# The last three steps of each macaron half in an order of their own, and the mixer's small tables spread over other steps

### What is the reference?

```python
def _layer(x, wqkv, qs, ksc, wo, lg, lb, w1, b1, w2, b2):
    h = shift_token(x)                     # second half of the features comes from the token before
    q, k, v = to_heads of split(h @ wqkv, 3)
    q, k = rotary_xpos(l2norm(q) * qs, l2norm(k) * ksc)
    x = x + local_attention(q, k, v) @ wo  # windows of 64, each with the one before it
    h = layernorm(shift_token(x)) * lg + lb
    a, g = split(h @ w1 + b1, 2)
    return x + (a * gelu(g)) @ w2 + b2

def mixer(x):                              # _L0_attn_ref
    x, z = split(in_proj_w @ x, 2)
    x = silu(causal_conv4(x) + conv_b)
    K = 2 * real(sum_n C * dB * exp(dt * A * ell))   # A, C complex, 16 terms for each channel
    x = causal_convolution(x, K) + D_skip * x
    return out_proj_w @ (x * silu(z))

x = x + 0.5 * ffn(layernorm(x))            # ffn: _layer twice (DEPTH = 2)
x = x + mixer(layernorm(x))
x = x + 0.5 * ffn(layernorm(x))
```

### What was edited?

In both halves the pipeline loop now ends after step 33, and what followed is written out for each engine. There the attention of the last tile is interleaved with the blocks of the chunk before the last one, the last tile's division on VectorE comes before the gate products, and the norm of the last chunk is centred in another bank before the down projection. The first half's last up projection moves from the mixer into this part; the two gate (z) units that the mixer had first are now among its last. The 20 power operations run in steps 1 to 8 (before: 3 to 13), the sines follow step 9's GELUs (before: step 13's), the exponential runs in step 10, the product with it is cut in two for steps 11 and 12, and the coefficients and the convolution weights take steps 13, 14, 16 and 17. The loads of the mixer's parameters are issued earlier.

```diff
-PIECE_OPS = {k: 3 if k % 4 == 1 else 1 for k in range(18, 34)}
+PIECE_OPS = {k: 3 if k % 4 == 1 else 1 for k in range(18, 33)}
+POWER_OPS = {1: 2, 2: 3, 3: 3, 4: 3, 5: 3, 6: 2, 7: 2, 8: 2}
...
@@ -697,6 +690,51 @@
                 if ups_at(k) is not None:
                     ups(ups_at(k), k)
 
+            last_l, i, cg, n = DEPTH - 1, RUN - 1, c0 + LCHUNKS - 2, inner_norm(m, LCHUNKS - 1)
+            first, second, third = HB_ORDER
+            pe.wait_ge(s_yn, n)
+            pe.wait_ge(s_sqq, t0 + RUN)
+            pe.wait_ge(s_sqk, t0 + RUN)
+            up_block(pe, last_l, first)
+            prob_transposes(i)
+            pe.wait_ge(s_exp, t0 + RUN)
+            up_block(pe, last_l, second)
+            out_project(i - 1, STEPS)
+            context(i, STEPS)
+            out_project(i, STEPS)
+            pe.wait_ge(s_res, t0 + RUN)
+            pe.wait_ge(s_eo, t0 + RUN)
+            up_block(pe, last_l, third)
+            if m == 0:
+                kernel_rows(pe, 0)
+            pe.wait_ge(s_hid, FB * cg + 1)
+            pe.wait_ge(s_hsh, 32 * (cg + 2))
+            norm_center(pe, n, QB, hsh)
+            if m == 0:
+                kernel_rows(pe, 1)
+                norm_var(pe, n, QB)
+            pe.wait_ge(s_hid, FB * cg + FB)
+            down_blocks(pe, last_l)
+            if m:
+                norm_var(pe, n, QB)
+            norm_spread(pe, n, QB)
+            if m == 0:
+                pe.wait_ge(s_ep1, RUN)
+                pe.wait_ge(s_mac, 3)
+                norm_center(pe, MIX_N[2], TQ, main(2))
+            pe.wait_ge(s_yn, n + 1)
+            up_block(pe, last_l, first)
+            if m == 0:
+                pe.wait_ge(s_kp, 1)
+            up_block(pe, last_l, second)
+            if m == 0:
+                norm_var(pe, MIX_N[2], TQ)
+            pe.wait_ge(s_fin, cg + 1)
+            up_block(pe, last_l, third)
+            if m:
+                pe.wait_ge(s_hid, FB * (cg + 1) + FB)
+                down_blocks(pe, last_l)
...
+                if m == 0 and c == 0:
                     wf = w_t.rearrange("p c g t -> p c (g t)")
                     act.wait_ge(s_pw, POWER_STEPS)
                     for i in range(2):
                         act.activation(wf[:, i, :], wf[:, i, :], ACT.Sin).then_inc(s_trig, 1)
-                    act.activation(grow, grow, ACT.Exp).then_inc(s_mag, 1)
 
...
+                if m == 0 and k == 1:
                     act.wait_ge(s_mp, 32)
-                    act.wait_ge(s_kz, 16)
                     act.activation(sm[:, 0, :], prm[:, 0, :], ACT.Exp).then_inc(s_dt, 1)
                 if live(k - 2):
                     query_copy(k - 2)
                     key_copy(k - 2)
-                    if ups_at(k - 1) is not None and not (m == 0 and k == 14):
+                    if m == 0 and k == 10:
+                        act.activation(grow, grow, ACT.Exp).then_inc(s_mag, 1)
+                    elif ups_at(k - 1) is not None:
...
+            cg, n = c0 + LCHUNKS - 2, inner_norm(m, LCHUNKS - 1)
+            gelu_block(act, cg, 0)
+            prob_copy(RUN - 1, 0, TK, s_p0, s_ep0)
+            prob_copy(RUN - 1, 1, TQ, s_p1, s_ep1)
+            gelu_block(act, cg, 1)
+            context_copy(RUN - 1)
+            gelu_block(act, cg, 2)
+            norm_square(act, n, QB, y)
+            if m == 0:
+                norm_square(act, MIX_N[2], TQ, xcols(xa, 2))
+            for u in range(FB):
+                gelu_block(act, cg + 1, u)
...
                 if m == 0:
-                    for _ in range(0 if k < 3 else 2 if k < 9 else 3 if ups_at(k) is not None else 1):
-                        if power < POWER_STEPS:
...
-                    if k == 14:
-                        spread_powers(dve)
-                    elif 15 <= k <= 17:
-                        coefficients(dve, k - 15)
+                    for _ in range(POWER_OPS.get(k, 0)):
+                        if power == 0:
+                            dve.wait_ge(s_mp, 32)
+                            dve.wait_ge(s_dt, 1)
+                        power_step(dve, power)
+                        power += 1
+                    if k == 11:
+                        spread_powers(dve, 0)
+                    elif k == 12:
+                        spread_powers(dve, 1)
+                    elif k == 13:
+                        coefficients(dve, 0)
+                    elif k == 14:
+                        coefficients(dve, 1)
+                    elif k == 16:
+                        conv_weights(dve)
+                    elif k == 17:
+                        coefficients(dve, 2)
...
                 if ups_at(k) is not None:
-                    gate_blocks(dve, c0 + ups_at(k))
+                    for u in range(FB):
+                        gate_block(dve, c0 + ups_at(k), u)
+
+            cg, n = c0 + LCHUNKS - 2, inner_norm(m, LCHUNKS - 1)
+            recip(RUN - 1)
+            gate_block(dve, cg, 0)
+            if m == 0:
+                for piece in range(3 * len(PIECES) - 3, 3 * len(PIECES)):
+                    table_op(dve, piece)
+            residual(RUN - 2)
+            gate_block(dve, cg, 1)
+            residual(RUN - 1)
+            gate_block(dve, cg, 2)
+            if m == 0:
+                norm_vare(dve, n, QB)
+                kernel_copy(dve)
+                norm_scale(dve, n, QB, y)
+                finish_chunk(dve, cg)
+                norm_vare(dve, MIX_N[2], TQ)
+                norm_scale(dve, MIX_N[2], TQ, xcols(xa, 2))
+            else:
+                finish_chunk(dve, cg)
+                norm_vare(dve, n, QB)
+                norm_scale(dve, n, QB, y)
+            for u in range(FB):
+                gate_block(dve, cg + 1, u)
+            if m:
+                finish_chunk(dve, cg + 1)
...
-        def spread_powers(dve):
-
-            dve.wait_ge(s_mag, 1)
-            dve.wait_ge(s_trig, 2)
+        def spread_powers(dve, c):
+
+            if c == 0:
+                dve.wait_ge(s_mag, 1)
+                dve.wait_ge(s_trig, 2)
             wf = w_t.rearrange("p c g t -> p c (g t)")
-            dve.tensor_tensor(wf, wf, bc(grow.unsqueeze(1), (P, 2, GR * NTV)), ALU.mult).then_inc(s_w, 1)
-            dve.wait_ge(s_w, 1)
-            dve.tensor_copy(wl, w_t[:, :, :, NTV - 1])
-            dve.tensor_copy(wi2[:, 0, :], w_t[:, 1, :, NTV - 1])
-            dve.tensor_scalar(wi2[:, 1, :], w_t[:, 1, :, NTV - 1], -1.0, None, ALU.mult)
+            dve.tensor_tensor(wf[:, c, :], wf[:, c, :], grow, ALU.mult).then_inc(s_w, 1)
+            if c:
+                dve.wait_ge(s_w, 2)
+                dve.tensor_copy(wl, w_t[:, :, :, NTV - 1])
+                dve.tensor_copy(wi2[:, 0, :], w_t[:, 1, :, NTV - 1])
+                dve.tensor_scalar(wi2[:, 1, :], w_t[:, 1, :, NTV - 1], -1.0, None, ALU.mult)
...
+        def conv_weights(dve):
+
+            dve.wait_ge(s_mc, 16 * MIX_LOADS)
+            dve.tensor_tensor(ipk, cw, bc(ipw[:, 0:DIN].unsqueeze(1), (P, 4, DIN)), ALU.mult).then_inc(s_ipk, 1)
+
+        def kernel_rows(pe, h):
+
+            if h == 0:
+                pe.wait_ge(s_cb, 1)
+                pe.wait_ge(s_e, len(PIECES))
+                pe.wait_ge(s_hid, FB * (LCHUNKS - 2) + 2)
+            for s in range(GR // 8):
+                for c in range(2):
+                    for j in range(4):
+                        g = 4 * (GR // 8 * h + s) + j
+                        last = pe.matmul(bank[2 + h][32 * j:32 * j + GC, s * P:(s + 1) * P], cb[:, c, g, :],
+                                         powers(c, g), start=(c == 0), stop=(c == 1), skip_group_check=True)
+            last.then_inc(s_kk, 1)
+
+        def kernel_copy(dve):
+
+            dve.wait_ge(s_kk, 2)
+            for h in range(2):
+                last = dve.tensor_copy(kp[:, 4 * h:4 * h + 4, :], bank[2 + h][:, :].rearrange("p (s t) -> p s t", t=P))
+            link(dve, last)
+            dve.tensor_tensor(kp[:, :, 0], kp[:, :, 0], dsk, ALU.add).then_inc(s_kp, 1)
 
...
-            if i < 3 * CHUNKS:
-                return i - 2 * CHUNKS, 2
-            return i - 3 * CHUNKS, 3
+            if i < XU:
+                return divmod(i, 2)
+            return i % CHUNKS, 2 + (i - XU) // CHUNKS
...
 
         def x_bank(j):
...
-            pe.wait_ge(s_hsh, 32 * LCHUNKS)
-            pe.wait_ge(s_fin, last_c)
-            pe.wait_ge(s_eo, RUN)
-            norm_center(pe, 13, OB, hsh)
-            pe.wait_ge(s_ep1, RUN)
-            pe.wait_ge(s_mc, 16 * MIX_LOADS)
+            cg = LCHUNKS - 1
+            norm_spread(pe, MIX_N[2], TQ)
+            pe.wait_ge(s_ipk, 1)
+            pe.wait_ge(s_hid, FB * cg + 1)
             project_in(0)
-            pe.wait_ge(s_res, RUN)
-            pe.wait_ge(s_mac, 3)
-            norm_center(pe, 14, OT, main(2))
-            norm_var(pe, 13, OB)
+            pe.wait_ge(s_hid, FB * cg + FB)
+            down_blocks(pe, DEPTH - 1)
             project_in(1)
-            norm_spread(pe, 13, OB)
-            norm_var(pe, 14, OT)
-
```

(146 more changed lines are left out.)

### What did one profiled run look like?

One profiled execution on the slowest core, in us unless ns is written; L12 is line 12 of the kernel. 1 busy time (PEld: TensorE's weight loads), 2 busy tenths in 40 slices (PEclk: granted clock), 3 DMA queues, 4 the chain that ended last, 5 costly groups with the idle time before them and its releaser, 6 DMA issues. The chain is left out here.

```text
span 920.5 us, 22982 instructions
## 1 busy us (share of the span) xinstructions
PE 834.7 (91%) x8896; PEld 552.2 (60%) x8896; DVE 607.7 (66%) x1205; ACT 587.9 (64%) x1749; POOL 508.6 (55%) x239
## 2 busy tenths in 40 slices
PE   4799998899999998899988958999999999999966
PEld 2376665666666666565567625766766666666642
DVE  3599897689889997521053337876866768777531
ACT  1478878677878787524431226878778777878741
POOL 4888766586776765020000039886768676676500
PEclk9999999899999999899998979999999999999997
DMA  6233321112121211046386402211211212121110
GB/s 211 51 77 105 115 48 24 42 30 47 24 47 25 47 25 36 1 109 161 90 214 183 161 13 58 47 36 36 48 36 36 47 24 48 26 46 25 36 32 25
DMA packets 55695, 57.29 MB, mean 62 GB/s; under 512 B 5242, under 2 KB 40484, under 8 KB 55204
## 3 DMA queue, kind: packets, MB, share of 16 engines
q1 hardware_dynamic: 55588, 55.84, 23.1%
HBM read 27.25 MB, written 3.41 MB: 33 GB/s over the span
## 5 line engine op out<-in xcount | busy, mean ns | idle before, releaser
L942 POOL TENSOR_TENSOR arena<-arena 128x1024 f32<-128x1024 f32 x64 | 151.0, 2359 | 141.2 <-DVE arena L821 140.3
L949 POOL TENSOR_TENSOR rn<-smax,exp_half 128x16 f32<-128x16 f32 x64 | 187.1, 2924 | 24.0 <-DVE smax L860 21.5
L757 ACT ACTIVATE arena<-bank,mx 128x128 f32<-128x128 f32 x512 | 180.1, 396 | 1.5 <-DVE mx L830 1.5
L371 POOL TENSOR_TENSOR rstd<-vare,exp_half 128x4 f32<-128x4 f32 x28 | 28.8, 1028 | 223.9 <-DVE vare L365 223.9
L957 POOL TENSOR_TENSOR arena<-arena,rn 128x1024 f32<-128x1024 f32 x64 | 130.5, 2040 | 5.0
L757 ACT ACTIVATION_READ_ACCUMULATOR arena<-bank,mx 128x1 f32 x512 | 121.7, 238 | 0.0
L830 DVE TENSOR_REDUCE mx<-bank 128x4 f32<-128x512 f32 x128 | 82.1, 682 | 29.8 <-PE bank L534 28.2
L819 DVE TENSOR_TENSOR arena<-bank,arena 128x512 f32<-128x512 f32 x128 | 87.4, 683 | 17.0 <-PE bank L478 15.9
L842 DVE TENSOR_TENSOR arena<-arena,rsum 128x512 f32<-128x512 f32 x128 | 91.0, 752 | 2.2
L419 PE MATMUL bank<-arena,w 128*128 128x512 f32 (+1 forms) x192 | 88.5, 609 | 1.8 <-DVE xa L382 0.9
L578 PE MATMUL bank<-arena,vk 128*64 128x64 f32 x2048 | 76.2, 226 | 13.4 <-ACT arena L729 8.6
(11 more groups left out here) (166 smaller groups left out, 1508.5 us busy)
## 6 DMA issues: line engine op xcount, KB each, us to landing
vk<-vk SPq DMA_DIRECT2D x128, 128.0 KB, 2.3
arena<-kpad SPq DMA_DIRECT2D x32, 512.0 KB, 7.3
arena<-xa SPq DMA_DIRECT2D x32, 128.0 KB, 2.4
arena<-xb SPq DMA_DIRECT2D x32, 128.0 KB, 2.4
arena<-in_wqkv SPq DMA_DIRECT2D x4, 768.0 KB, 5.0
rotd<-arena SPq DMA_DIRECT2D x1, 2048.0 KB, 7.4
arena<-rotd SPq DMA_DIRECT2D x2, 1024.0 KB, 8.4
x_main<-in_x SPq DMA_DIRECT2D x4, 256.0 KB, 3.9
```

Source lines behind the costliest of these rows:

```text
L757: last = act.activation(prob[:, r, j, :], SC[r][:, j * P:(j + 1) * P], ACT.Exp, bias=mx[:, 4 * r + j:4 * r + j + 1], accum_out=esum[:, t % ...
L942: pool.tensor_tensor(t1[t % 2], t1[t % 2], t2[t % 2], ALU.add).then_inc(s_add, 1)
L949: pool.tensor_tensor(rn[:, :], smax[:, t % 2, :], exp_half[:, :], ALU.pow).then_inc(s_rn, 1)
```

### How fast was the old version?

| | |
|---|---|
| median of 3 runs | 918.2 us (917.15 to 921.04) |
| the profiled execution | 922.4 us, span 920.5 us |
| TensorE busy | 834.7 us (91%) |
| VectorE, ScalarE, GpSimd busy | 607.7 us (66%), 587.9 us (64%), 508.6 us (55%) |
| mean granted TensorE clock | 0.965 of full |

### What happened to the run time?

Run time went down by 0.77%.

The changed kernel takes 911.75 us (median; 909.55 to 913.66) against 918.77 us before, measured beside it: a ratio of 0.9923, 95% interval 0.9902 to 0.9943, so 7.0 us faster. The profiled execution took 909.55 us (span 907.6 us). The two profiled spans lie 12.9 us apart, nearly twice the timed gain, so this pair of traces alone overstates the change.

What follows compares the result with a forecast made beforehand. It took the last steps as latency-bound, TensorE waiting for the last division, a transfer and a norm. Gains of 6 (end), 3 (first half's end) and 3 (sines), minus 2 (products), made 10 us: 908 us, range 902 to 915.

Steps and rivals of the forecast that it cites:

- the very end: Second half's last steps: early division and down projection behind the shift transfer save 6 us on the path setting the end.
- the end of the first half: First half's last steps in the new order: 3 us gained, after moved gate projections and a new wait on VectorE.
- the moved sines: Around step 13: sines four steps earlier, exponential later, the 1.82 us product halved; 3 us gained.
- products moved into the first steps: Steps 1 to 5: eight products of about 0.9 us each move in; 2 us lost.
- the last transposes: Last probability transposes on TensorE at the very end: forecast 5.5 us sooner.
- the centring: Centring at the very end, at 896.80 before: forecast near 890.7.
- the 3.00 us that TensorE idled for the last division: At the very end, idle before the last probability transposes, because the division stands behind three gate products on VectorE.
- I reach it near 411: Start of the first half's last down projection, 416.38 before: forecast near 411 in the new order.
- the new wait for the earlier chunk's finish: First half's end: centring of chunk 2 now waits on VectorE; counted within the 3 us gain, no separate size.
- Two of those steps have slack on VectorE, three little: Steps 1 to 5: the reason given for charging the eight moved products 2 us.
- The strongest other way: All eight products on the path (7 us), first half's gain lost, end gives 3: 922 us; no separate chance given.

### Why was the prediction right, and which of its terms were off?

The forecast was 908 us, 10 us less, made of 6 us at the very end, 3 us at the end of the first half, 3 us from the moved sines, and 2 us lost to products moved into the first steps. The time fell by 7.0 us (5.2 to 9.0) to 911.75 us. The direction and the main cause were right; three of the four terms were mis-sized. That their sum still came within 3 us is in part luck: the sines gave 3 us more than forecast and the end 0.75 us more, while the products cost 3.7 us more and the first half's end missed its 3 us.

- **Main cause: the second half's last steps.** With that part alone the kernel took 0.9909 of its time before (0.9882 to 0.9936), and with that part alone undone 0.9993 (0.9971 to 1.0014). From the first up projection of the last-but-one chunk to the last up projection the trace shows 27.82 us before and 21.07 after, 6.75 us less, where 6 were forecast. The steps fit too, counted from that first up projection: the last transposes start 5.26 us sooner (5.5 forecast), the centring, which opens the last norm, 6.20 us sooner (6.1 forecast). Before, the chain to the last shift transfer (the DMA that hands the second half of a token's features to the next token) waited for the gate products twice: the last division stood behind them on VectorE, and the down projection, which needs them, stood in the chain on TensorE. The change takes both out. The prediction opened with the 3.00 us that TensorE idled for the last division; taking away that wait alone is not enough. With the division early but the down projection still first, the kernel took 0.9981 (0.9964 to 0.9999): TensorE did the transposes sooner, then waited for the gate products, and began the down projection 9.23 us after the first up projection, against 9.34 before; the stretch of 27.82 us was still 27.63. The down projection moved alone was not run. It held 2.59 us of the chain before (886.71 to 889.30); by that estimate more than half of the 6.75 us comes only with both moves together.
- **The end of the first half: 3 us forecast, about none seen.** The failing step is "I reach it near 411", the start of the first half's last down projection, which began at 416.38 before. The last down projection does start at 410.98, but that execution was 3.56 us ahead at step 33 already. From VectorE's reciprocal of the softmax sums in step 33 (it runs once a step) it is 47.2 us, against 49.0 before: 1.8 us gained, and gate projections of 1.8 us now follow that came before. What ate the gain is in the trace of the changed kernel: the new wait for the earlier chunk's finish (2.26 us) that the prediction named without charging the lower clock behind it, and a wait of 1.49 us at the next projection, which by the program waits for the first gate product; on VectorE these stand behind chunk 2's norm and start at 406.62. This part was not run alone. From the reciprocal of step 33 to that of step 3 of the second half, four traces with the old order at this end take 193.6 to 197.9 us (mean 195.2) and four with the new order 193.5 to 195.3 us (mean 194.5): a gain under 1 us, less than they scatter. The times agree: with the second half's end undone, tables and first half together gave 0.6 us (between 2.7 gained and 1.3 lost).
- **The sines: 3 us forecast, about 6 seen.** The step that they had stretched is 8.9 us shorter (18.4 to 9.5 us), the step that they moved to is 1.8 us longer, and three later steps together lost 1.2 us. The forecast's 3 us is less than the idle time of 3.79 us alone; the lower clock behind it, which it named, was worth another 2.82 us (the same work took 8.50 us before and 5.68 after).
- **The products in the first steps: 2 us forecast as loss, 5.7 seen.** "Two of those steps have slack on VectorE, three little" charged less than the duration of the three products in the full steps (2.7 us by its own 0.9 us each). With one product fewer in each of the three full steps the kernel took 0.9864 of its time before (0.9837 to 0.9891) where the change takes 0.9923, about 5.4 us less (2.3 to 8.5, an estimate from the two intervals). A delayed VectorE queue cost TensorE a wait of 2.33 us for a norm and a stretch at the lower clock. So the tables, forecast at a gain of 1 us, gave none that could be measured: moved alone, they left the kernel at 0.9996 (0.9973 to 1.0019).
- **The strongest other way** (all products on the path, the first half's gain eaten by the new wait, 3 us from the end) came nearly true in two of its three parts, but the end gave twice what it granted, and the sines, for which it granted nothing, gave about 6 us.

What stays open: how much of the written-out order in the first half would be gained if its gate products stood ahead of chunk 2's norm; that was not tried.

### What carries over to other kernels?

At a tail that hangs on one last transfer, look for long work that needs nothing from that transfer and stands ahead of it: moving a 2.7 us down projection and its finish behind the transfer, together with a division put ahead of the gate products, was worth nearly 7 us, while the early division alone was worth little. Where a chain waits for the same work in two places, taking out one wait only moves it to the other. A product put into a step whose in-order engine has no slack is charged at its knock-on, not at its duration: price it by asking which instruction behind it in the queue another engine waits for. Before reading a few microseconds from one pair of traces, compare the same unchanged stretch in several traces.

### What did the runs show of the hardware?

The division on VectorE, two instructions that each read two tensors from on-chip memory, takes 1.29 us by itself and 2.76 us when it starts 0.44 us after a GpSimd product over 1024 columns. Which of the two stretches is decided by single instructions, not by the pair. In the changed kernel a product starts 0.56 us after the division's first instruction and 0.06 us ahead of its second (129.06): the second takes 2.40 us, and the product keeps its 1.90.

```profile
128.44 3.01 DVE L896 TENSOR_TENSOR arena<-arena,rsum 128x512 f32<-128x512 f32 x2
...
129.00 1.90 POOL L1045 TENSOR_TENSOR arena<-arena,rn 128x1024 f32<-128x1024 f32 x1
```

With three products less (lines above), a product starts 0.60 us after the first instruction, within 0.01 us of the second (56.04): the division keeps its 1.29 us, and the product stretches to 2.45. The Trainium skill, "GPSIMD Engine Reference", section 1, says that GpSimd shares its SBUF interfaces with VectorE and that they contend when a VectorE instruction has two SBUF inputs; the trace agrees, with the sizes above.

The same idle time does not always bring the lower clock. In step 33 of the second half TensorE idles 1.87 us for the shift transfer in the changed kernel and goes on at full clock; in the kernel with the second half's end alone it idles 1.85 us at the same instruction and then runs at the lower clock (changed kernel first, then that one):

```profile
857.90 1.10 PE L344 MATMUL bank<-arena,consts 128*128 128x512 f32 x2 [1.87 <-DMA arena<-xb]
858.84 1.02 PE L482 MATMUL bank<-arena 128*128 128x512 f32 x2
```

```profile
858.88 1.74 PE L346 MATMUL bank<-arena,consts 128*128 128x512 f32 x2 [1.85 <-DMA arena<-xb]
860.42 1.91 PE L496 MATMUL bank<-arena 128*128 128x512 f32 x2
```

The granted clock is 1.00 from 856 to 864 us in the first, 0.77 and 0.80 in the two stretches of 4 us from 857 to 865 us in the second. That step takes 9.11 us in the one and 10.73 us in the other. With three products less, where this half's program is that of the changed kernel, TensorE idles 1.87 us there too, and the step takes 10.75 us. Such episodes of about 1.6 us, falling on different steps in different executions, are probably part of why two profiled spans can differ by more than two medians do.
